# The head of a graph attention kernel: h0 turned with only its mean taken off, fp in two loads, head 0's query column first

### What does this kernel compute?

```python
h = jnp.maximum(_layernorm(x), 0.0)            # (x - mean) / sqrt(var + eps)
feat_proj = (feats @ fc_w + fc_b).reshape(bs, n, HEADS, dim).transpose(0, 2, 1, 3)   # feats is h, 8 heads, dim 128
q = feat_proj @ q_w + q_b
k = feat_proj @ k_w + k_b
logits = q + jnp.swapaxes(k, -1, -2)
masked = logits + (1.0 - adj_mat[:, None]) * NEG
masked = jax.nn.leaky_relu(masked, negative_slope=0.01)
attn = jax.nn.softmax(masked, axis=-1)
out = attn @ feat_proj                         # (bs, 8, n, 128)
out = out.transpose(0, 2, 1, 3).reshape(bs, n, HEADS * dim)
out = out @ fp_w + fp_b + feats
x = x + jax.nn.sigmoid(out)
# then a second layer: layernorm, a convolution branch, a distance-kernel branch, a gated update
```

### What does the change do?

- x is centred by a row sum and a subtraction, and h0 is turned without the division; the moments and the reciprocal root are computed meanwhile. The root is multiplied onto the scores when DVE reads them from PSUM, onto v_col (as v_scale) for the values, and onto h0 where y is made, by tile.
- fp is loaded in two parts, heads 0 and 1 ahead of the second half of fc_t; the score weights are computed in two halves among the turned tiles; the warm-up is 16 and 2 products instead of 18 and 4, and its last two wait for the mean instead of the first moments.
- k_diag is gone: k_max itself is broadcast against the identity.
- Head 0's query column is shifted, clipped and exponentiated first and alone; those of the other heads come later.
- The very first ring tile is filled in two spans of 256 columns, and its products start after the first span.
- ACT, not DVE, rectifies the second half of the turned h0.

```diff
-WARM_UP = (18, 4)
+WARM_UP = (16, 2)
...
-        w_kq_ps, bias_ps = banks[:, 5, :].rearrange("p (h c) -> p h c", h=H), banks[:, 4, 0:H]
+        w_kq_ps, bias_ps = banks[:, 5, :].rearrange("p (h c) -> p h c", h=H), banks[:, 2, 0:H]
...
         def _(sp):
...
-            for i in range(2):
-                sp.dma_start(half(fc_t.rearrange("p h i -> p (h i)"), i), half(fc_t_in, i)).then_inc(fc_loaded[i], 16)
-            sp.dma_start(fp.rearrange("p h d -> p (h d)"), fp_in).then_inc(fp_loaded, 16)
+            fc_cols, fp_cols = (buf.rearrange("p h d -> p (h d)") for buf in (fc_t, fp))
+            sp.dma_start(half(fc_cols, 0), half(fc_t_in, 0)).then_inc(fc_loaded[0], 16)
+            sp.dma_start(fp_cols[:, 0:2 * D], fp_in[:, 0:2 * D]).then_inc(fp_loaded[0], 16)
+            sp.dma_start(half(fc_cols, 1), half(fc_t_in, 1)).then_inc(fc_loaded[1], 16)
+            sp.dma_start(fp_cols[:, 2 * D:], fp_in[:, 2 * D:]).then_inc(fp_loaded[1], 16)
...
-                    pe.wait_ge(ln[0]["s_mv"], 1)
+                    pe.wait_ge(ln_shift_ready, 1)
...
-            def turn_h0(part):
-                pe.wait_ge(ln[0]["s_out"], part + 1)
-                pe.wait_ge(h0_act_ready, part + 1)
-                for t in range(*LN_PARTS[0][part]):
+            def turn_h0(pair):
+                part, by_act = pair // 2, pair % 2
+                pe.wait_ge(h0_act_ready if by_act else ln[0]["s_out"], part + 1)
+                for t in (2 * pair, 2 * pair + 1):
...
-                last.then_inc(h0_turned, 1)
+                if by_act:
+                    last.then_inc(h0_turned, 1)
             def score_bias():
...
             def first_value_weights():
-                pe.wait_ge(fp_loaded, 16)
+                pe.wait_ge(fp_loaded[0], 16)
...
             def other_value_weights(first, end):
+                pe.wait_ge(fp_loaded[1], 16)
...
-                last.then_inc(w_product, 1)
+                    if h in (5, H - 1):
+                        last.then_inc(w_product, 1)
             def scores_and_values(t):
...
+            def score_weights(part):
+                pe.wait_ge(fc_loaded[part], 16)
+                for h in range(part * H // 2, (part + 1) * H // 2):
+                    last = pe.matmul(w_kq_ps[:, h, :], fc_t[:, h, :], vecs[:, 0:KQ_WIDE], start=True, stop=True)
+                last.then_inc(kq_product, 1)
+
...
-            for h in range(H):
-                if h % (H // 2) == 0:
-                    pe.wait_ge(fc_loaded[h // (H // 2)], 16)
-                last = pe.matmul(w_kq_ps[:, h, :], fc_t[:, h, :], vecs[:, 0:KQ_WIDE], start=True, stop=True)
-            last.then_inc(kq_product, 1)
             turn_h0(0)
+            turn_h0(1)
+            score_weights(0)
+            turn_h0(2)
+            first_value_weights()
+            turn_h0(3)
+            score_weights(1)
             score_bias()
-            first_value_weights()
-            turn_h0(1)
...
-            pe.wait_ge(b_sum_ready, 1)
             for t in range(T):
...
-            other_value_weights(2, 6)
+            other_value_weights(2, 5)
             pe.wait_ge(k_part_ready, 1)
...
-            other_value_weights(6, H)
-            pe.wait_ge(k_diag_ready, 1)
-            pe.matmul(km_ps, ones[0:H, :], k_diag[:, :], start=True, stop=True).then_inc(k_max_spread, 1)
+            other_value_weights(5, H)
+            pe.wait_ge(k_max_ready, 1)
+            pe.matmul(km_ps, k_max[:, :].to_broadcast([H, P]), ident[0:H, 0:H], start=True, stop=True).then_inc(k_max_spread, 1)
             second_values(4, 5, 6, 7)
...
             def turn_query_rows():
-                pe.wait_ge(r_col_ready, 1)
+                pe.wait_ge(r_col_ready, 2)
...
                 for t in range(T):
...
-                    pe.wait_ge(tile_filled, T * j + t + 1)
+                    if j + t == 0:
+                        pe.wait_ge(first_cols_filled, 1)
+                    else:
+                        pe.wait_ge(tile_filled, T * j + t + 1)
...
                     scores = ring[:, tile_slot(j, t), :]
...
+                        if j + t == 0 and i == 2:
+                            pe.wait_ge(tile_filled, 1)
...
-                    last = act.activation(h0[:, t, :], x_in[:, t, :], ACT.Identity, bias=ln_shift[:, t:t + 1],
-                                          scale=ln[0]["rstd"][:, t:t + 1])
+                    last = act.activation(h0[:, t, :], x_in[:, t, :], ACT.Identity, bias=ln_shift[:, t:t + 1])
...
-            act.wait_ge(kq_product, 1)
-            copy(w_kq.rearrange("p (i h) -> p h i", i=2), w_kq_ps[:, :, 0:2]).then_inc(w_kq_ready, 1)
             act.wait_ge(h0_turned, 1)
...
             act.wait_ge(w_product, 1)
             copy(w_val[:, 0:2, :].rearrange("p h d -> p (h d)"), w_first_ps).then_inc(w_val_ready, 1)
+            act.wait_ge(h0_turned, 2)
+            act.activation(half(h0_t, 1), half(slot_b, 1), ACT.Relu).then_inc(h0_t_ready[1], 1)
+            act.wait_ge(kq_product, 2)
+            copy(w_kq.rearrange("p (i h) -> p h i", i=2), w_kq_ps[:, :, 0:2]).then_inc(w_kq_ready, 1)
...
-            act.wait_ge(q_ready, 1)
-            act.activation(r_col[:, :, :], r_col[:, :, :], ACT.Exp, scale=-HALF_SPAN).then_inc(r_half_ready, 1)
-            act.wait_ge(r_half_ready, 1)
-            act.activation(r_col[:, :, :], r_col[:, :, :], ACT.Square, scale=HALF_C).then_inc(r_col_ready, 1)
+            def query_columns(n, heads):
+                act.wait_ge(q_ready, n)
+                act.activation(r_col[:, heads, :], r_col[:, heads, :], ACT.Exp, scale=-HALF_SPAN).then_inc(r_half_ready, 1)
+                act.wait_ge(r_half_ready, n)
+                act.activation(r_col[:, heads, :], r_col[:, heads, :], ACT.Square, scale=HALF_C).then_inc(r_col_ready, 1)
+
+            query_columns(1, slice(0, 1))
...
                 for t in range(T):
...
+                    if h == 0 and t == 3:
+                        query_columns(2, slice(1, H))
                     if t == 0:
...
+                        act.wait_ge(v_scale_ready, 1)
...
-                                   scale=v_col[:, t, h:h + 1]).then_inc(values_ready, 1)
+                                   scale=v_scale[:, t, h:h + 1]).then_inc(values_ready, 1)
             def scale_pair(k):
...
-                                       ACT.Copy, scale=v_col[:, t, h:h + 1]).then_inc(values_ready, 1)
+                                       ACT.Copy, scale=v_scale[:, t, h:h + 1]).then_inc(values_ready, 1)
             def store_query_rows():
...
-                    act.activation(y[:, :, :], h0[:, :, :], ACT.Relu).then_inc(y_ready, 1)
+                    act.wait_ge(ln[0]["s_rstd"], 2)
+                    for t in range(T):
+                        last = act.activation(y[:, t, :], h0[:, t, :], ACT.Relu, scale=ln[0]["rstd"][:, t:t + 1])
+                    last.then_inc(y_ready, 1)
...
                     copy(w_val_hi, w_rest).then_inc(w_val_hi_ready, 1)
...
             def normalise(layer, src, dst, part):
...
-                if layer == 0:
-                    b = (a + b) // 2
-                    dve.scalar_tensor_tensor(out=ln_shift[:, b:b + 2], in0=s["mv"][:, b:b + 2, 0], scalar=-1.0,
-                                             in1=s["rstd"][:, b:b + 2], op0=ALU.mult, op1=ALU.mult)\
-                       .then_inc(ln_shift_ready, 1)
...
-            dve.wait_ge(x_loaded[0], 16)
-            moments(0, x_in, 0)
-            dve.wait_ge(x_loaded[1], 16)
-            moments(0, x_in, 1)
+            def centre(part):
+                a, b = LN_PARTS[0][part]
+                dve.wait_ge(x_loaded[part], 16)
+                dve.tensor_reduce(x_sum[:, a:b], x_in[:, a:b, :], AX.X, ALU.add).then_inc(x_summed, 1)
+                dve.wait_ge(x_summed, part + 1)
+                dve.tensor_scalar(ln_shift[:, a:b], x_sum[:, a:b], -1.0 / D, None, ALU.mult).then_inc(ln_shift_ready, 1)
+                dve.wait_ge(ln_shift_ready, part + 1)
+                for t in range(a, (a + b) // 2):
+                    last = dve.tensor_scalar(h0[:, t, :], x_in[:, t, :], ln_shift[:, t:t + 1], None, ALU.add)
+                last.then_inc(ln[0]["s_out"], 1)
+
+            centre(0)
+            centre(1)
...
-            normalise(0, x_in, h0, 0)
-            normalise(0, x_in, h0, 1)
+            moments(0, x_in, 0)
+            moments(0, x_in, 1)
...
-            dve.wait_ge(h0_turned, 2)
-            dve.tensor_scalar(half(h0_t, 1), half(slot_b, 1), 0.0, None, ALU.max).then_inc(h0_t_ready[1], 1)
+            root = ln[0]["rstd"]
+            dve.wait_ge(ln[0]["s_rstd"], 2)
             dve.wait_ge(k_scored, 1)
-            dve.tensor_copy(kq_sb[:, 0:6, :].rearrange("p (b k) c -> p b k c", k=3), kqv_ps[:, 0:2, :, 0:KQ])
+            dve.tensor_tensor(kq_sb[:, 0:6, :].rearrange("p (b k) c -> p b k c", k=3), kqv_ps[:, 0:2, :, 0:KQ],
+                              root[:, 0:6].rearrange("p (b k) -> p b k", k=3)[:, :, :, None].to_broadcast([P, 2, 3, KQ]), ALU.mult)
```

(43 more changed lines are left out.)

### What did one profiled run look like?

One profiled execution on the slowest core, in us unless ns is written; L12 is line 12 of the kernel. 1 busy time (PEld: TensorE's weight loads), 2 busy tenths in 40 slices (PEclk: granted clock), 3 DMA queues, 4 the chain that ended last, 5 costly groups with the idle time before them and its releaser, 6 DMA issues.

```text
span 201.2 us, 3894 instructions; the slowest of 8 cores (199.3 to 201.2 us)
## 1 busy us (share of the span) xinstructions
PE 195.2 (97%) x1567; PEld 188.6 (94%) x1567; DVE 170.7 (85%) x340; ACT 68.9 (34%) x151; POOL 14.8 (7%) x22
## 2 busy tenths in 40 slices
PE   8899999999999999999999999999999999999992
PEld 8898899999999999999999999999989899987892
DVE  1613989999999999999999988768879799999585
ACT  2325381310220032160040040001764895973441
POOL 0600000090000000000000023000202000000000
PEclk9969999999999999999999999999999999999999
DMA  6799419803030300300300000000111011000003
GB/s 166 206 315 334 171 18 237 337 7 104 0 107 0 80 28 0 107 0 10 98 2 0 3 0 0 3 0 0 23 25 20 9 20 18 0 0 0 0 0 104
DMA packets 8160, 12.85 MB, mean 64 GB/s; under 512 B 5008, under 2 KB 5840, under 8 KB 7504
## 3 DMA queue, kind: packets, MB, share of 16 engines
q1 hardware_dynamic: 7920, 12.32, 21.5%
q10 hardware_dynamic: 224, 0.30, 0.4%
HBM read 11.53 MB, written 0.56 MB: 60 GB/s over the span
## 4 chain that ended last, share of the span: by engine, by line
PE 92%; DMA 4%; ACT 2%; DVE 1%; SPq 1%; issue 0%
PE banks L544 57%; PE banks L592 9%; PE banks L644 5%; PE banks L662 4%; DMA fc_t<-in_fc_t 4%; PE banks L706 2%; PE banks L633 2%; PE banks L466 1%; PE banks L465 1%; PE banks L467 1%; PE banks L446 1%; PE banks L569 1%; PE banks L562 1%; PE banks L426 1%; ACT values L751 1%; PE banks L484 1%
## 5 line engine op out<-in xcount | busy, mean ns | idle before, releaser
L544 PE MATMUL banks<-values,ring 128*128 128x129 f32 x1024 | 116.0, 275 | 0.3 <-ACT values L751 0.3
L544 PEld LDWEIGHTS banks<-values,ring 128*128 128x128 f32 x1024 | 115.2, 192 | 0.5 <-issue 0.5
L1004 DVE SCALAR_TENSOR_TENSOR ring<-r_row,p_col,adj_t 128x1024 f32<-128x1024 f32 (+2 forms) x72 | 70.7, 1042 | 4.4 <-PE banks L544 4.3
L763 ACT ACTIVATE values<-banks,v_col 128x128 f32<-128x128 f32 x48 | 13.0, 382 | 31.2 <-PE banks L467 31.2
L1025 DVE SCALAR_TENSOR_TENSOR y<-banks,rden,y 128x128 f32<-128x128 f32 x64 | 17.6, 344 | 0.4
L712 ACT ACTIVATE values<-v_col 128x8 f32<-128x8 f32 x8 | 1.4, 212 | 34.0 <-PE banks L467 33.4
L1004 DVE SCALAR_TENSOR_TENSOR ring<-banks,p_col,adj_t 128x512 f32<-128x512 f32 x16 | 10.8, 744 | 2.5 <-ACT v_col L742 1.8
L1125 DVE TENSOR_TENSOR ring<-ring,adj_t 128x1024 f32<-128x1024 f32 x8 | 9.8, 1221 | 0.5 <-ACT ring L880 0.5
L712 ACT ACTIVATE kern_hi_tiles<-ring 128x1024 fp32r<-128x1024 f32 x8 | 8.5, 1058 | 4.3 <-DVE ring L1125 4.2
L1134 DVE TENSOR_TENSOR kern_lo_tiles<-ring,kern_hi_tiles 128x1024 fp32r<-128x1024 f32 x8 | 9.8, 1221 | 0.0
L592 PE MATMUL banks<-conv_hi 128*128 128x256 f32 (+1 forms) x34 | 8.4, 284 | 0.0
(11 more groups left out here) (215 smaller groups left out, 274.2 us busy)
## 6 DMA issues: line engine op xcount, KB each, us to landing
adj_t<-in_adj_t SPq DMA_DIRECT2D x4, 1024.0 KB, 15.6
r_row<-r_rows SPq DMA_DIRECT2D x7, 512.0 KB, 4.2
layer<-in_raw SPq DMA_DIRECT2D x1, 1472.0 KB, 11.2
fc_t<-in_fc_t SPq DMA_DIRECT2D x2, 256.0 KB, 5.9
fp<-in_fp SPq DMA_DIRECT2D x1, 512.0 KB, 8.2
out_t<-ring SPq DMA_DIRECT2D x4, 128.0 KB, 1.8
late<-in_late SPq DMA_DIRECT2D x1, 368.0 KB, 11.6
ring<-x_blocks SPq DMA_DIRECT2D x16, 20.0 KB, 1.9
```

Of the source, the lines that this page charges most:

```text
L544: last = pe.matmul(o_block(j, i), block(scores, first + i), values[h % 4][:, t, :], start=(t == 0 and i % 3 == 0), stop=(t == T - 1), skip ...
L763: act.activation(values[h % 4][:, t, 0:D], slot_b[:, (2 * i + h % 2) * D:(2 * i + h % 2 + 1) * D], ACT.Copy, scale=v_col[:, t, h:h + 1]).t ...
L1004: dve.scalar_tensor_tensor(out=ring[:, tile_slot(j, t), cols], in0=rows, scalar=p_col[:, t, h:h + 1], in1=adj_t[:, t, cols], op0=ALU.max, ...
```

### What were the times without the change?

| what | before |
|---|---|
| time, median of 3 runs | 202.02 us (202.02 to 202.05) |
| the profiled execution's own time | 203.01 us |
| its span, slowest core (core 1) | 201.2 us |
| spans of the other cores | 199.3 (core 0), 199.9 to 200.2 |
| mean granted TensorE clock | 0.992 on core 1, 0.996 to 1.000 on the others |
| busy share, core 1 | TensorE 97%, DVE 85%, ACT 34%, POOL 7% |
| chain that ended last, core 1 | PE 92%, DMA 4%, ACT 2%, DVE 1% |
| bytes moved, core 1, the 5 us slices from 0 to 25 us | 166, 206, 315, 334, 171 GB/s |
| attention products (line 544) | 1024 of 128x129 columns, 116.0 us |

### Did it help?

Change in run time: -0.3%.

The changed kernel takes 201.3 us against 202.03 us: the ratio is 0.997, with a 95% interval of 0.996 to 0.9981. Run again later on another chip it took 201.07 us against 202.07 us there, ratio 0.994 (0.9913 to 0.9967). It is faster, by 0.7 to 1.0 us; 2.3 us were forecast.

What follows compares the result with a forecast made beforehand. From about 20 us one long TensorE run (97% busy) bounds the kernel; the change moves its start. 1.45 + 0.25 + 0.35 + 0.1 + 0.35 = 2.5 us, some taken back by the clock: 199.7 us, range 198.9 to 201.1.

Steps and rivals of the forecast that it cites:

- The start of the scores: Loads ahead of the scores: 384 KB fewer, about 1.2 us; scores start near 10.75 us, 1.45 us sooner.
- The shorter chain after the scores: Between scores and attention: k_diag gone 0.25 us, head 0's column in one small operation 0.35, smaller exponentials about 0.1.
- The first tile in halves: First ring tile of 512 columns, 0.67 us to fill, handed over in halves: 0.35 us saved.
- The adjacency: Adjacency loads during the attention: the last ends by about 24 us, before its tile is wanted.
- The clock: TensorE's clock early on: more cores may fall, costing up to 1.6 of 2.5 us; likeliest no drop or a short one.
- That rival: Clock drop on some core lasting through scores and row spreading: 3 us lost, 202.5 us; chance of slower 0.05.

### Why the forecast had the right sign and too large a size

The forecast was 199.7 us, 2.3 below before, in a range from 198.9 to 201.1; the kernel took 201.3 us. It failed in three steps: the start of the scores was put down to the loads, small operations were counted in full though TensorE had other work queued beside them, and the loss in DVE's and TensorE's later work was not in it at all.

**The cause of the gain.** TensorE works nearly without a break from the first attention product to the end, so an earlier start of that run is a shorter kernel. It starts at 17.6 us in place of 19.7. The largest part of these 2.1 us is TensorE's own work that is gone ahead of the scores: four warm-up products fewer, about 0.9 us by the traces, though not tried alone. With only the warm-up, the loads, the turning and the late root changed the kernel took 201.22 us, with only the shorter chain behind the scores 201.48 us, against 202.08 us; a core's span fell by 0.88 and 0.55 us in the mean.

**The largest single loss, which the forecast did not have at all,** is a gap of 0.30 to 0.33 us in DVE's stream at about 153 us, far from anything that the change touches. With three tiny DVE operations added earlier the same kernel took 200.74 us in place of 201.00 and the mean core 0.39 us less, and the gap was gone from all eight cores. About 0.12 of the 0.39 us is not the gap but small steps between the first pair products and the second layer, a stretch of 109.51 us that fell to 109.39. What makes them is open. The gap stood where 315 recorded DVE instructions ran ahead of the operation, and not with 311, 312, 314 or 318. That it goes with the number of instructions ahead of it, is alike on every core and has no releaser points to the supply of instructions, and a recorded 8 KB packet of instructions moved as well: it starts 0.63 to 0.95 us behind the operation with the gap, and 3.6 us ahead of it with the three operations added. The Trainium skill, in "Runtime: NRT & Kernel Launch", section "Instruction fetch mechanics", has each engine's instructions refilled in fixed blocks, and the cost of crossing into the next "mostly hidden". By that rule a change of the count moves the crossing, and the traces fit; if the gap is such a crossing, it was not hidden at this operation, where 0.32 us showed. That the packet and the gap are cause and effect is not shown, as the packet starts after the gap.

**The start of the scores** was put 1.45 us sooner, reckoned from the 384 KB fewer bytes ahead of them. The size was off: over six profiles of kernels with the new head the mean start is 10.78 us, over the two with the old one 11.96, so 1.2 us. And the cause was another in the main. Before, a load is on the chain to the scores on only four of the eight cores. On the other four TensorE worked from its first warm-up product on, with 0.08 to 0.20 us of idle time between the warm-up and the scores, and the scores still came 0.7 to 1.7 us sooner. The change had also taken out four warm-up products, eight passes at 0.11 us or 0.9 us of TensorE's time, a term that the forecast's sum does not have. The warm-up ends at 7.02 us in place of 8.01, and from there to the scores it takes 3.58 us in place of 3.95. So about 1.0 of the 1.36 us between these two profiles is the earlier end of the warm-up, and 0.4 is shorter waits for loads and a little less work. A kernel with the shorter warm-up alone was not run; how much of the 0.9 us the old order of loads would have taken back is open. The forecast took its figure from one core, 5, whose second fc_t half and fp were waited for; there the two profiles differ by 1.49 us, as forecast, but by luck, as the warm-up's end gives 0.54 of them and the rest 0.95.

Two readings in that sum were off too. The eight passes that took 1.10 us are four heads already, as each product runs as two passes; after the change four heads took 0.84 or 0.85 us on the chain, and the forecast counted 0.55. And 9.7 + 0.55 + 0.20 makes 10.45, not 10.75.

**The shorter chain after the scores** was put at 0.7 us: 0.25 for k_diag, 0.35 for head 0's column first, 0.1 for smaller exponentials. From the scores to the spreading of head 0's rows it gave 0.37 (5.58 to 5.21 us). This step failed in kind too. The operations did go, but beside them TensorE had queued work: the change itself put one more value weight between turning the key maxima and spreading them, three in place of two, and ten passes of second values ahead of the row spreading. The chain of after shows no gap between them, with 7.0 us of TensorE from scores to first product and no DVE or ACT in it. With k_diag gone k_max takes 0.56 us to its use in place of 0.58: the product waits for the weights instead.

**The first tile in halves** was put at 0.35 us and gave 0.36 at the first product (2.16 to 1.80 us from row spreading), but 0.15 of it came back at once: the second half of the tile is not there when the first two blocks are done, and head 0's jobs take 15.89 us in place of 15.74. So it is worth 0.2.

**The adjacency** was said to end by about 24 us, before its tile was wanted. The end was right, but not that it would not be waited for. DVE waits for it until 22.1 to 24.5 us, by core, as the attention starts 2.1 us sooner and DVE fills tiles faster than they are used: 2.1 us a core where it was 0.9. On most cores TensorE has work in hand and loses nothing; on some it loses 0.3 to 1.3 us. In the first profile this made the slowest core. With head 0's jobs freed of the later loads each core took 15.9 us for them. The mean price is small. A core's span was 0.13 us shorter than in the kernel with the three added DVE operations, neither having the gap (200.58 against 200.74 us in time); that kernel was 0.12 us quicker later on for the other reason, so the price is about 0.25 us, an estimate. It may hold a further shortening of the head back, which was not tried.

**The clock** was feared to fall on more cores, for 1.6 us. It did not: in place of waiting idle between loads, TensorE had warm-up products and then turned tiles and weights in hand up to 10 us, and the granted clock stayed at 1.00 throughout the head. That rival, and with it a slower kernel at 202.5 us, is not borne out.

Added up in the mean of a core: 1.2 for the scores, 0.37 for the chain, 0.2 for the tile, less 0.25 for the adjacency and 0.39 for the gap and the small steps, make 1.13 us; 1.01 was measured. The 0.12 that is left is within what single profiles differ by in the start of the scores (10.58 to 10.94 us), and is not settled further. On the first chip the time fell by 0.7, with the slowest core at 199.5 us in the median where the second chip had 199.2; why it was less there stays open.

### What carries over to other kernels?

When operations are taken off a chain that hops between engines, look at what the engine at the far end has queued ahead of its next link: the gain ends where its own work begins, here at 0.37 of 0.7 us. Before a gain is put down to loads, look on how many cores a load is on the chain at all, and count the work that the edit takes off the engine itself, here 0.9 us of warm-up. Take the size of a shift from all cores and not from one, and hold each transfer that ends at a fixed time against the new, earlier moment of its use. A difference under half a per cent may come from a place that the edit doesn't touch: lay the two traces side by side along their whole length, and try whether a few idle instructions move it.

### What did the runs show of the hardware that was not expected?

- A DVE wait of 0.30 to 0.33 us with no releaser, at the same operation on all eight cores and in each profile of the unaltered change and of the moved load, and absent with three more DVE operations ahead of it. With it went 0.39 us of a core's span, 0.12 of them between the first pair products and the second layer.
- An 8 KB instruction packet that started 0.63 to 0.95 us behind that operation started 3.57 to 3.62 us ahead of it once three operations were added.
- One DVE operation fewer between two TensorE products (k_diag, 0.25 us with its gap) changed the time from k_max to the second of them by 0.02 us, as one more value weight in TensorE's queue filled it.
- A load of 128 KB moved from ahead of 4 MB of adjacency to behind it, worth 0.4 us of bytes, left the kernel at 201.0 us, as it was.
